# Attention and gene-FFN kernel, 16 tiles on one core: opening reordered, last two tiles written out with their gene weights turned by TensorE

### What does this kernel compute?

```
x = x + (softmax(rope(ln(x) @ Wq) @ rope(ctx @ Wk).T / 4) @ (ctx @ Wv)) @ Wout + bout     # 32 heads of 16
xn      = rms_norm(ln(x)) * norm_w
logits  = xn @ Wc.T / max(temperature, 0.1)                # 128 x 1024 genes
top_vals, top_idx = top_k(logits, 32)
expressed = softmax(top_vals) @ genes[top_idx]             # 128 x 64
x = x + tanh(expressed @ Wd.T) * xn * (expressed @ Wu.T) * scale
```

### Which lines change?

In the opening: `project_q(1)` (with the second tile's query projection) comes behind `transpose_max(0)`; the load of x of tile 2 is issued with the first weight loads; the load of Wout (1 MB) goes behind the first turned q; the split of Wout stands behind `code_scale`; x of tile 1 is normalised and split earlier; the turning jobs of the gene codes and of the down and up weights stand at other places. The tensor engine gets more warm-up transposes. In the end: iteration stops earlier on ScalarE, VectorE and TensorE, and `last_tiles` lists what is left. For tiles 14 and 15 the gene weights are masked in two halves, turned by TensorE in float32 into `dense`, copied by ScalarE, and multiplied with the unsplit genes; the last tile's gate is applied to the up product beside tanh.

```diff
 (SyncE)
             def load_codes():
                 sp.wait_ge(s_xT, 16)
                 for k in range(3):
                     load_wc(k)
-                sp.dma_start(wout_raw, wout.rearrange("(k p) n -> p k n", p=P)).then_inc(s_wout, 16)
+                next_x(2)
                 load_wc(3)
             def load_bout():
                 sp.wait_ge(s_turned[0], 16)
+                sp.dma_start(wout_raw, wout.rearrange("(k p) n -> p k n", p=P)).then_inc(s_wout, 16)
                 sp.dma_start(bout_sb[:], ...).then_inc(s_bout, 16)
...
                 if first(t3):
+                    turn_x(1)
                     load_bout()
-                    next_x(2)
-                    turn_x(1)
                     load_late()
...
-                if t7 is not None:
+                if t7 is not None and not turned_by_pe(t7):
                     turn_w(t7)
 (VectorE)
             def finish_codes():
+                find_code_largest(2)
                 find_code_largest(3)
                 largest_of_all(WC)
-                wout_lo()
                 code_scale()
                 scale_up()
+                genes_largest()
+                wout_lo()
...
+            def last_mask(t):
+                dve.wait_ge(s_rem[3], t + 1)
+                dve.wait_ge(s_gexp, t + 1)
+                for n, done in enumerate((s_gw_first, s_gw)):
+                    half = slice(n * 512, (n + 1) * 512)
+                    nc.vector.scalar_tensor_tensor(gene_w[:, half], rest[:, half], REMOVED, gene_w[:, half],
+                                                   ALU.is_equal, ALU.mult,
+                                                   accum_out=(first_sum, gene_sum)[n][:]).then_inc(done, 1)
...
             def last_gate(t):
+                dve.wait_ge(s_upp, t + 1)
+                dve.wait_ge(s_ginv, t + 1)
+                nc.vector.scalar_tensor_tensor(xn[:], gene[:, 512:1024], inv_gene_sum[:], yn_of(t), ALU.mult,
+                                               ALU.mult).then_inc(s_t1, 1)
+            def last_combine(t):
                 dve.wait_ge(s_tanh, t + 1)
-                nc.vector.tensor_tensor(down[:], down[:], yn_of(t), ALU.mult).then_inc(s_t1, 1)
+                dve.wait_ge(s_t1, t + 1)
+                nc.vector.tensor_tensor(down[:], down[:], xn[:], ALU.mult).then_inc(s_t2, 1)
...
+            def last_tiles():
...
+                find_top(BEFORE_LAST, 3)
+                remove_top(BEFORE_LAST, 3)
+                last_mask(BEFORE_LAST)
+                last_sum(BEFORE_LAST)
+                find_top(LAST, 0)
...
+                remove_top(LAST, 3)
+                last_mask(LAST)
+                last_sum(LAST)
+                last_e_lo(LAST)
+                last_gate(LAST)
+                last_combine(LAST)
+                last_finish(LAST)
 (ScalarE)
+            def read_last_wT(t, n):
+                act.wait_ge(s_last_wT, last_halves(t, n))
+                act.wait_ge(s_eT, t)
+                nc.scalar.activation(last_wT[:, n * 512:(n + 1) * 512], dense[:, n * 512:(n + 1) * 512],
+                                     ACT.Copy).then_inc(s_last_wTr, 1)
...
 (TensorE)
+            def last_transpose_w(t, n):
...
+                for g in range(4 * n, 4 * n + 4):
+                    last = nc.tensor.transpose(dense[:, g * P:(g + 1) * P], gene_w[:, g * P:(g + 1) * P], ident[:])
+                last.then_inc(s_last_wT, 1)
+            def last_express(t):
...
+                    last = nc.tensor.matmul(gene[0:GD, 0:P], genes_sb[:, g], last_wT[:, g * P:(g + 1) * P],
+                                            start=(g == 0), stop=(g == GK - 1))
+            def last_tiles():
+                logits0(BEFORE_LAST, 1)
+                project_out(LAST)
+                logits(BEFORE_LAST, 1)
+                keep_busy(13)
+                express(LAST - 2)
+                keep_busy(4)
+                down_up(LAST - 2, 0)
+                down_up(LAST - 2, 1)
+                logits0(LAST, 0)
+                logits0(LAST, 1)
+                logits(LAST, 1)
+                keep_busy(7)
+                for n in range(2):
+                    last_transpose_w(BEFORE_LAST, n)
+                keep_busy(2)
+                last_express(BEFORE_LAST)
+                keep_busy(7)
+                down_up(BEFORE_LAST, 0)
+                down_up(BEFORE_LAST, 1)
+                keep_busy(18)
+                for n in range(2):
+                    last_transpose_w(LAST, n)
+                keep_busy(2)
+                last_express(LAST)
+                keep_busy(2)
+                down_up(LAST, 1)
+                down_up(LAST, 0)
...
             project_k(0)
             project_q(0)
+            keep_warm(16)
             project_v(0)
...
                 if first(t3):
-                    project_q(1)
...
                 if t3 is not None:
                     transpose_max(t3)
                 if first(t3):
                     spread(WC)
-                if later(t2) and not (isinstance(t2, int) and t2 == 1):
+                if later(t2):
                     project_q(t2)
...
-            run(pe, 7, iteration)
+            run(pe, 7, iteration, TILES + 3)
+            last_tiles()
```

More of the change, by code:

```diff
@@ L81, in build @@
         wT = stage_a[:, 3072:4096].bitcast(f16)
+        last_wT = stage_a[:, 3072:4096]
         qk_sb = stage_b[:, 0:1024]
@@ L128, in build @@
         s_setup = sem("dve_setup")
-        s_wq_h, s_wk_h, s_wv_h, s_wout_h = (sem(n) for n in ("wq_h_done", "wk_h_done", "wv_h_done", "wout_h_done"))
+        s_wkv_h, s_wq_h, s_wout_h = (sem(n) for n in ("wkv_h_done", "wq_h_done", "wout_h_done"))
         s_job, s_job_h, s_job_l = (sem(n) for n in ("wT_in_psum", "wT_h_done", "wT_split"))
@@ L133, in build @@
             "angles_ready", "scales_ready", "constants_ready", "up_weights_scaled"))
-        s_split_k = [sem(f"wk_split{k}") for k in range(CK)]
-        s_split_v, s_split_q, s_split_out = sem("wv_split"), sem("wq_split"), sem("wout_split")
+        s_split_k, s_split_v, s_split_q, s_split_out = (sem(f"{w}_split") for w in ("wk", "wv", "wq", "wout"))
         s_largest, s_spread, s_w_scale = ([sem(f"{w}_{what}") for w in ("wq", "wc", "norm", "genes")] for what in (
@@ L172, in build @@
         s_w_h, s_w_l, s_wT = sem("gene_w_hi_done"), sem("gene_w_lo_done"), sem("gene_wT_turned")
+        s_gw_first, s_last_wT, s_last_wTr = (sem(n) for n in (
+            "last_gene_w_half_done_or_summed", "last_gene_wT_half_in_psum", "last_gene_wT_half_read"))
         s_split_genes = sem("genes_split")
@@ L222, in build, with turned_by_pe, last_halves @@
         block = stack.enter_context(nc.Block())
+        BEFORE_LAST, LAST = TILES - 2, TILES - 1
         def last_tile(t):
-            return isinstance(t, int) and t == TILES - 1
+            return isinstance(t, int) and t == LAST
+        def turned_by_pe(t):
+            return isinstance(t, int) and t >= BEFORE_LAST
+        def last_halves(t, n):
+            return 2 * (t - BEFORE_LAST) + n + 1
         def first(t):
@@ L246, in run @@
                 iteration(*(i - n if n else i for n in range(lags)))
-            for i in range(TILES, TILES + lags - 1):
+            for i in range(TILES, stop or TILES + lags - 1):
                 iteration(*tiles(i))
@@ L508, in iteration @@
                     finish(t7)
-                if later(t2):
+                if later(t2, 1):
                     x_lo(t2)
@@ L515, in iteration @@
                     ln1(t1)
-                if t6 is not None:
+                if t6 is not None and not turned_by_pe(t6):
                     w_lo(t6)
@@ L533, in _ @@
             ln1(1)
+            x_lo(1)
             run(pool, 8, iteration)
@@ L694, in gene_exp @@
                 act.wait_ge(s_ntop, t + 1)
-                if not first(t):
+                if last_tile(t):
+                    act.wait_ge(s_last_wT, last_halves(BEFORE_LAST, 1))
+                elif not first(t):
                     act.wait_ge(s_w_h, t)
@@ L736, in iteration @@
                     exp_group(t3, 3)
+                if isinstance(t3, int) and t3 == 1:
+                    job_hi(8)
+                    job_hi(9)
                 if later(t2):
@@ L750, in iteration @@
                     split_hi(t2, 0)
-                if later(t1):
+                if later(t1, 1):
                     norm1_apply(t1)
@@ L754, in iteration @@
                     attn_hi(t3)
+                if first(t3):
+                    job_hi(2)
+                    job_hi(3)
                 if isinstance(t3, int) and t3 == 1:
                     genes_hi()
-                if later(t1):
+                if later(t1, 1):
                     x_hi(t1)
@@ L772, in iteration @@
                     read_logits(t4, 0)
[L773 to L777, removed]
                 if t2 is not None:
@@ L786, in iteration, with last_e_hi @@
                     read_q(t1)
+                if first(t2):
+                    wout_hi()
```

(184 more changed lines are left out.)

47 lines of the change are left out of this document (14 added, 33 removed).

### Where does the old version spend its time?

The page is one execution under the profiler, slowest core; times in us unless marked ns, Lnnn a source line. Parts: engine busy times, 40 slices in busy tenths (PEclk is TensorE's granted clock), DMA queues, the critical chain, the costliest instruction groups (busy, mean ns, idle before and its releaser), DMA issues.

```text
span 501.4 us, 10933 instructions
## 1 busy us (share of the span) xinstructions
PE 424.0 (85%) x3766; PEld 259.5 (52%) x3766; DVE 410.5 (82%) x677; ACT 280.8 (56%) x409; POOL 301.7 (60%) x272
## 2 busy tenths in 40 slices
PE   3756668987998999999899999999999899686985
PEld 3332445545555656565556555656565556353342
DVE  4674965498999798989998989898999897977671
ACT  3440747366665767575657574748475757452320
POOL 3011936457586778686868686868686868231430
PEclk9975898899999999999999999999999999999899
DMA  5766050614436364535354444444443644203202
GB/s 200 251 167 128 3 136 3 127 54 107 97 86 139 86 139 86 139 84 137 84 125 96 118 102 116 105 116 105 116 105 95 106 86 107 70 19 84 64 22 63
DMA packets 147920, 51.03 MB, mean 102 GB/s; under 512 B 139296, under 2 KB 141360, under 8 KB 147888
## 3 DMA queue, kind: packets, MB, share of 16 engines
q1 hardware_dynamic: 146800, 49.44, 41.6%
q10 hardware_dynamic: 1088, 1.18, 0.7%
HBM read 12.60 MB, written 4.19 MB: 33 GB/s over the span
## 4 chain that ended last, share of the span: by engine, by line
PE 43%; DVE 31%; issue 12%; DMA 6%; ACT 5%; DVEq 1%; SPq 1%; ACTq 0%; POOLq 0%
PE dense L1294 13%; DVE stage_b L1090 11%; PE gene L1294 9%; DVE top L1082 8%; PE gene L1449 5%; PE score_b L1294 4%; DVE row_max L1015 3%; DMA stage_a<-wc_raw 2%; PE dense L1417 2%; DMA stage_b<-L_xattn_Wq_dram 2%; PE score_a L1361 2%; ACT stage_b L689 2%; DVE attn L1032 2%; PE score_b L1361 1%; PE dense L1402 1%
## 5 line engine op out<-in xcount | busy, mean ns | idle before, releaser
L1082 DVE MAX8 top<-stage_b 128x8 f32<-128x1024 f32 x64 | 78.5, 1226 | 11.2 <-ACT stage_b L689 6.2
L1090 DVE MATCH_REPLACE8 stage_b<-top,stage_b 128x1024 f32<-128x1024 f32 x64 | 77.1, 1205 | 0.0
L456 POOL TENSOR_TENSOR stage_b<-stage_b,cos_t 128x512 f32<-128x512 f32 x30 | 38.2, 1274 | 58.2 <-issue 58.2
L1402 PE MATMUL dense<-stage_a,v_ext 128*32 128x128 f32 x1024 | 42.4, 286 | 8.1 <-ACT stage_a L651 7.7
L1294 PE MATMUL dense<-wq_h,xT 128*128 128x512 f16 x128 | 44.3, 408 | 1.4 <-DVE wq_l L954 1.4
L1449 PE MATMUL gene<-wcT_h,yT 128*128 128x512 f16 x128 | 45.1, 394 | 0.1
L477 POOL TENSOR_TENSOR parts<-turned,parts 128x512 f16<-128x512 f32 x30 | 34.9, 1164 | 12.3 <-issue 12.2
L1294 PE MATMUL gene<-wcT_h,yT 128*128 128x512 f16 x128 | 40.8, 380 | 0.6 <-DVE down L1129 0.6
L457 POOL TENSOR_TENSOR stage_b<-stage_b,sin_t 128x512 f32<-128x512 f32 x30 | 40.4, 1346 | 0.0
L504 POOL TENSOR_TENSOR x_ring<-x_ring,down 128x512 f32<-128x512 f32 (+1 forms) x15 | 28.1, 1876 | 19.6 <-DVE down L1129 19.6
L498 POOL TENSOR_TENSOR down<-down,yn_ring 128x512 f32<-128x512 f32 x15 | 19.4, 1293 | 33.5 <-ACT down L724 33.5
(11 more groups left out here) (175 smaller groups left out, 1121.4 us busy)
## 6 DMA issues: line engine op xcount, KB each, us to landing
out_dram<-x_ring SPq DMA_DIRECT2D x16, 256.0 KB, 2.2
x_ring<-x_dram SPq DMA_DIRECT2D x15, 256.0 KB, 2.7
ctx_sb<-ctx_dram SPq DMA_DIRECT2D x16, 128.0 KB, 2.1
wc_raw<-L_ffn_Wc_dram SPq DMA_DIRECT2D x4, 512.0 KB, 6.1
stage_b<-L_xattn_Wq_dram ACTq DMA_DIRECT2D x4, 256.0 KB, 5.7
stage_a<-L_xattn_Wkv_dram SPq DMA_DIRECT2D x2, 512.0 KB, 8.4
stage_a<-L_xattn_Wout_dram SPq DMA_DIRECT2D x1, 1024.0 KB, 8.7
qT<-neg_maxT SPq DMA_DIRECT2D x32, 8.0 KB
```

The lines of the kernel that those rows point to most:

```text
L456: pool.tensor_tensor(halves(qk_cos), halves(qk_sb), trig(cos_t, t), ALU.mult).then_inc(s_cosm[n], 1)
L1082: nc.vector.max(top[:, 8 * n:8 * n + 8], logit if n == 0 else rest).then_inc(s_top[n], 1)
L1090: nc.vector.match_replace(rest, top[:, 8 * n:8 * n + 8], logit if n == 0 else rest, REMOVED).then_inc(s_rem[n], 1)
L1402: last = nc.tensor.matmul(dense[rows, at:at + P], v_ext[:, head], probs[g % 2][:, slot_at:slot_at + P], start=True, stop=True)
```

### How fast was the old version?

| what | value |
|---|---|
| measured time, median of 3 | 500.55 us |
| profiled execution: its own time / its span | 503.35 us / 501.4 us |
| mean granted TensorE clock (share of full speed) | 0.966 |
| busy, share of span: TensorE, VectorE, GpSimd, ScalarE | 85%, 82%, 60%, 56% |

### What was predicted before the run?

The prediction took VectorE to bound the middle and chains of single steps to set the time at both ends: 500.55 - 10 (end) - 6 (opening) = 484.5 us, range 478 to 492 us.

### What happened to the run time?

Change in run time: -2.8%.

The changed kernel takes 487.88 us (median of four runs, 485.78 to 489.46) against 501.47 us before (median of four; the 500.55 us ahead of the prediction is the median of the first three). The ratio is 0.972, 95% interval 0.968 to 0.976, so the change is worth 13.6 us (12.2 to 15.8). The profiled execution took 485.78 us with a span of 484.0 us; it is the fastest of the four, and the profiled one of before (503.35 us, span 501.4 us) was slower than its median. So the two traces differ by 17.4 us, more than the medians do.

What follows compares the result with a forecast made beforehand.

Steps and rivals of the forecast that it cites:

- 10 us at the end: Behind and just ahead of the last search: shorter turning and gate, 6.5 us, plus 3.5 us of closed idle time.
- 6 in the opening: Before the pipeline fills: 6 us for two TensorE waits of 4.24 and 6.36 us, the second only partly won.
- The turning of the gene weights on TensorE: Behind the last mask: float32 turning and a half-tile copy replace splitting and DMA, saving about 5.8 us.
- The gate beside tanh: In the chain behind the last mask: applying the last tile's gate while tanh runs saves another 0.7 us.
- 3.57 us of idle time ahead of the last search: VectorE before tile 15's search: combining tile 13 amid tile 14's search readies the logits in time, 3.5 us more.
- The wait of 4.24 us for x of tile 2: In the opening's chain: the 4.24 us wait for this load goes whole.
- The 6.36 us of the second q ahead of the turned maxima: In the opening: project_q(1) fills the maxima's DMA time instead; partly won, since late loads may hold that DMA.
- The middle of the span: Between opening and end: bound by VectorE, it stays as it is; no gain counted.
- The rival in which Wout's late load delays the whole pipeline: First maxima and output projection come late, some 8 us; with a lower tail clock 504 us; slower by over 0.5%: 0.04.
- the tail run at the lower clock: At the end, within the 504 us rival: less filler work leaves TensorE at the lower granted clock, eating the gain.

### Why was the prediction right, and which of its terms were not?

The main cause of the 13.6 us is the end of the span. The new end alone, with the old opening, took 491.25 us against 501.38, 10.1 us less; the reordered opening alone took 496.29 us, 5.1 us less. The forecast was 484.5 us, 16 us less, as 10 us at the end and 6 in the opening. The end came out as forecast, for the most part by the mechanism that was forecast. The opening came near its 6 us partly by luck: one of its two terms was worth nothing, the other 2.4 us of its 4.24, and the gap was filled by two effects that were not in the sum, a larger one for the change and one of 3 to 4 us against it.

- The turning of the gene weights on TensorE in place of splitting and DMA was to save 5.8 us. It held: from the start of the last mask to the start of the expression it took 8.4 us before and 2.5 us after, 5.9 us less. But the expression itself, now in float32, took 1.89 us instead of 1.08, and this 0.8 us was not in the sum. In all, from the last mask to the last add it took 14.3 us before and 8.9 us after, 5.4 us less. With the written-out lists kept and the weights turned by DMA again, it was 14.5 us.
- The gate beside tanh was to save another 0.7 us: this missed. The gate needs the up product, so TensorE now makes the up product first, and tanh starts 0.73 us behind it (the down product's three passes, 478.69 to 479.42 us). The gate's 0.7 us and that 0.7 us cancel: with the DMA turning and the new gate the chain was 14.5 us, not 13.6 (0.3 us of it a mask held up beside GpSimd).
- VectorE's 3.57 us of idle time ahead of the last search was to go, since the combine stands in the midst of the search before: the pause went. From the start of tile 14's search to the last mask the change gained 3.9 us. The pause ahead of tile 14's search, which the sum left out, fell as well, from 2.62 to 0.62 us, but the lead grew by only 0.7 us there. The prediction also counted the closed pause as the lists' own. With the lists and the DMA turning the kernel took 495.43 us, 0.9 us from the 496.29 us of the one with the old end, which is within the noise: VectorE waits beside GpSimd's split of tile 14's weights and for the late DMA, and the last search then takes 14.6 us instead of 11.7. That the turning of tile 14 on TensorE is what lets the lists pay is read from that trace; it was not tried for tile 14 alone.
- The wait of 4.24 us for x of tile 2 was to go whole. The wait went, but not all of it reached the end: loading x late again gave 490.32 us, 2.4 us more, and 3.5 us at the first MAX8.
- The 6.36 us of the second q ahead of the turned maxima were to be partly won by the order. This term is nothing: with the order undone the kernel took 487.44 us, against 487.88. The 6.36 us were also misread: 4.7 us of them were the second q, the rest six products of the context, which stand ahead of the turned maxima after the change too. The second q was slow before because TensorE had been idle for 6.07 us ahead of the scores and ran its products at the 1.2 GHz level (granted clock 0.51, 0.43 us from start to start). In the changed kernel, with x early, it runs at the 2.4 GHz level (granted clock 1.00, 0.22 us), 2.8 us in all. With x late again TensorE stood idle for 3.97 us at the same place, and the six products in front of the second q started 0.43 us apart. SyncE doesn't issue the maxima's DMA earlier anyhow: it was issued at 38.67 us, and at 39.12 us with the order undone.
- The rest of the opening was not taken apart, and it is larger than the part that was. Even with x of tile 2 late, the first row maxima came 5.7 us earlier than before. The first tile's q is turned 3.2 us earlier (issue at 26.50 instead of 29.71 us); that the first weights are split in another order is the likely reason, but it was not undone alone.
- The middle of the span was to stay as it is. It did, within 1.6 us: the lead was 5.8 us at the first MAX8 and 7.4 us at tile 13's search, some 325 us later. What was not foreseen lies in the second tile. The lead was 12.1 us at its row maxima and 5.8 us at the first MAX8, because the jobs that turn gene codes and down/up weights were moved into its chain. With these jobs where they stood before, the first MAX8 came at 93.7 instead of 99.3 us, and the kernel took 483.88 us, 4.0 us less (about 3 us by the ratios to the kernel before, whose intervals overlap slightly). So the change holds a part that works against it.
- The rival in which Wout's late load delays the whole pipeline did not come true: the second tile's maxima were 12.1 us early with it. That load was not tried alone; the queue of late loads holds the maxima's DMA for 1.9 us. Nor did the tail run at the lower clock: behind the last mask the down and up products started 0.23 us apart, before and after.

### What carries over to other kernels?

- Read the two ends of a pipelined kernel apart from its full middle. Behind the last item every operation is on the path, and an exchange through splits and a DMA, hidden in the full middle, cost 5.9 us more there than a turning by TensorE; undoing it for the last two items alone was enough.
- A long matmul ahead of a dependency may owe its length to the idle time before it. Find what left the engine idle before reordering: here loading x late again cost 2.4 us, and undoing the order of the matmul made no difference (487.44 against 487.88 us).
- When setup work is moved off one critical stretch, follow where it lands. Compare the lead at several anchors (here 9.6, 12.1 and 5.8 us): the place where it shrinks names what to put back.

### What did the runs show of the hardware?

- VectorE and GpSimd hold each other up. A one-column SCALAR_TENSOR_TENSOR took 1.89 us (462.77 to 464.66) while GpSimd's two-input operation ran (462.52 to 464.64), and 0.22 us without one. In the kernel before, GpSimd's last step for a tile took 2.12 us (from 467.99 us) beside a mask on VectorE that ended at 468.98 us, and 1.27 us in the changed kernel without one. The Trainium skill, page "SBUF — State Buffer", section "SBUF: two separate sides", says that a VectorE operation with two SBUF inputs and a GpSimd operation that reads SBUF exclude each other for a whole instruction; the traces agree: the one-column operation ended 0.02 us after GpSimd's.
- The time that SyncE takes to issue the same loads varies. The five issues for Wd, Wu and the genes took 3.3 us before (1.33, 1.46 and 0.51), where Wout's 1 MB had been issued 19 us ahead, and 5.9 us in the changed kernel (1.40, 2.61 and 1.87), right behind it. That Wout in flight is the cause is likely, but it was not moved alone. A later DMA of 8 KB waited behind them in the program's order.
- The float32 way was shorter in all, though its product was longer: expressing a tile's genes took 1.89 us in float32 and 1.08 us with split float16 weights, but the splits and the DMA that the latter needs took 7.1 us, against 1.27 us for the eight float32 turnings and 1.21 us for ScalarE's copies, in part at the same time.
